# A pipelined vision layer on one core: written-out steps, a rank from the comparison's own sums, and a mixing product in four row strips

### What does this kernel compute?

```python
# mixing products: five low-rank products, R = 32
xp = tanh((x + delta * mu0) @ W_x0.T).reshape(B, T, 5, R)
mus = einsum('blnr,hnr->blnh', xp, W_x2.reshape(HID, 5, R)) + x_bias
g = (x + delta * mus[:, :, 4]) @ W_g.T          # the fifth; r, w, k, v use the others

# token choice: T = 256 tokens, C = 128 kept
gate = sigmoid(token_inputs @ Wg)
_, idx = top_k(gate, C)
attn_in = take_along_axis(token_inputs, idx, axis=1)
...                                              # attention over the chosen tokens gives o
out = zeros_like(token_inputs).at[b, idx].set(o * gate_sel)
```

### Which lines change?

The loop is gone: every step is written out. STEP is rotated and reordered, and most lags are shifted to match. The comparison also sums itself along each token's row (`accum_out`), so `beaten` says how many tokens a token beats; `pick` is then one VectorE comparison of `beaten` with a constant row, in place of the four transposes and the copy. `slot_of` and the rank matmul stay, for the scatter. The fifth mixing product becomes four matmuls of 256 columns, each in a row strip and a PSUM bank of its own, with one activation for `low_g` ahead of them and four half-wide VectorE products behind. The window DMAs signal in two halves, and the next load is issued ahead of them.

```diff
 def run_steps(eng, units, stages):
-    first, last = min(map(lag, STEP)), units + max(map(lag, STEP))
-    start = max(map(lag, STEP)) + 1
-    turns = max(0, (units - start) // 2 - 1)
-    ...
-    for s in range(first, min(start, last)):
-        step(None, 0, s)
-    if turns:
-        with eng.Fori(0, turns) as i:
-            step(i, 2, start)
-            step(i, 2, start + 1)
-    for s in range(start + 2 * turns if turns else min(start, last), last):
-        step(None, 0, s)
+    for s in range(min(map(lag, STEP)), units + max(map(lag, STEP))):
         for stage in STEP:
+            u = Unit(None, 0, s - lag(stage))
+            if 0 <= u.first < units and stage in stages:
                 stages[stage](u)
@@ STEP, around sum1, o_turn, key, rank and pick
-    ... (DEPTH, "sum1"), (SCAN, "near1"), (SCAN, "level2"), (DEPTH, "o_turn"), (SCAN, "logit"),
-    (FRONT, "turn"), (SCAN, "near2"), (DEPTH, "y"), (SCAN, "level3"), (DEPTH, "key"), (MIX, "v"), (DEPTH, "rank"), ...
-    (DEPTH, "slot"), (DEPTH, "scatter"), (SCAN, "near"), (MIX, "low"), (DEPTH, "pick"), ... (DEPTH, "select"), ...
+    (DEPTH, "rank"), ... (DEPTH, "pick"), (DEPTH, "scatter"), (SCAN, "near"), (MIX, "low"), (MIX, "add1"), (DEPTH, "slot"),
+    (SCAN, "level5"), (DEPTH, "select"), ... (FRONT, "norm2"), (SCAN, "logit"),
+    (MIX, "v"), (DEPTH, "sum1"), (SCAN, "level3"), (FRONT, "turn"), (DEPTH, "o_turn"), (DEPTH, "key"), (DEPTH, "y"),
@@ ScalarE
-                for n in range(2):
-                    last = s.activation(low_g[:, n * N // 2:(n + 1) * N // 2], mix.bank(u, M_LOW(1))[n * FC * R:(n + 1) * FC * R, 0:N // 2], ACT.Tanh)
-                last.then_inc(mix.drain(u, M_LOW(1)), 1)
+                s.activation(low_g[:], mix.bank(u, M_LOW(1))[:, 0:N // 2], ACT.Tanh).then_inc(mix.drain(u, M_LOW(1)), 1)
-            def pick_stage(u):
-                copy(u, depth, D_PICK, pick[:].rearrange("p j s -> p (j s)"), readers=...)
@@ VectorE
-                    last = w.scalar_tensor_tensor(before[:, j], keys_t, sel(u, key)[:, j:j + 1], earlier[:, j % 2], ALU.subtract, ALU.is_lt)
+                    last = w.scalar_tensor_tensor(before[:, j], keys_t, sel(u, key)[:, j:j + 1], earlier[:, j % 2], ALU.subtract, ALU.is_lt, accum_out=beaten[:, j:j + 1])
+            def pick_stage(u):
+                dve.wait_ge(*depth.drained(u, D_KEY))
+                ...
+                w.tensor_tensor(pick[:], view(beaten_by, 0, [[0, NT], [1, C]]), view(beaten, 0, [[1, NT], [0, C]]), ALU.is_equal).then_inc(pick_ready.sem, 1)
+            def gate_mus(u):
+                for f in range(FC):
+                    for n in range(2):
+                        k, half = M_GATE(f, n), slice(n * N // 2, (n + 1) * N // 2)
+                        wait_banks(dve, Slots.filled, (mix, u, k), (mix, u, M_R))
+                        w.scalar_tensor_tensor(mixed[0][:, f, half], mix.bank(u, k)[:, 0:N // 2], x_bias(NMIX - 1, f), delta[:, f, half],
+                                               ALU.add, ALU.mult).then_inc(mix.drain(u, k), 1)
@@ TensorE
-                        if i == NMIX - 1:
-                            rows = slice(f * R, (f + 1) * R)
-                            lhs, rhs = w_x2g[rows], low_g[rows]
-                        mm(out[:], lhs, rhs, start=True, stop=True).then_inc(mix.fill(u, k), 1)
+            def gate_mus(u):
+                parts = [(f, n) for f in range(FC) for n in range(2)]
+                outs = enter(u, mix, *[M_GATE(f, n) for f, n in parts], needs=[(mix, u, M_LOW(1))])
+                for (f, n), out in zip(parts, outs):
+                    rows = STRIPS[FC * n + f]
+                    mm(out[:, 0:N // 2], w_x2g[rows], low_g[rows], start=True, stop=True).then_inc(mix.fill(u, M_GATE(f, n)), 1)
-            def pick_stage(u):
-                turn4(u, depth, D_PICK, lambda j: slot_of[:, j * P:(j + 1) * P], needs=[(depth, u, D_RANK)])
             def select(u):
                 pe.wait_ge(*xn2_ready.done(u))
-                out = enter(u, depth, D_SEL, needs=[(depth, u, D_PICK)])
+                pe.wait_ge(*pick_ready.done(u))
+                out = enter(u, depth, D_SEL)
@@ constants
+        "beaten_by": np.broadcast_to(T - 1 - np.arange(C), (P, C))
@@ SyncE, after the gray image is ready
+                if not opens(u):
+                    wait_banks(sp, Slots.filled, *[(front, back(u, 1), F_EDGE(r, 1)) for r in range(T // P)])
+                    load(nxt)
                 for img in range(1 if opens(u) else IMG):
                     fill_window(sp, img)
-                    load(nxt)
```

More of the change, by code:

```diff
@@ L184 @@
 M_MUS = lambda i, f: ("mus", i, f)
+M_GATE = lambda f, n: ("gate", f, n)
 M_R, M_W1, M_K = "r", "w1", "k"
@@ L194 @@
 S_OUT = lambda img: ("out", img)
-D_KEY, D_RANK, D_PICK, D_SEL, D_Q, D_K, D_V, D_OT, D_Y = "key", "rank", "pick", "sel", "q", "k", "v", "o_turn", "y"
+D_KEY, D_RANK, D_SEL, D_Q, D_K, D_V, D_OT, D_Y = "key", "rank", "sel", "q", "k", "v", "o_turn", "y"
 D_SCORE = lambda n: ("score", n)
@@ L206 @@
 STEP = [
[L207 to L214, removed]
@@ L215 @@
-    (DEPTH, "k"), (DEPTH, "peak0"), (DEPTH, "peak1"), (DEPTH, "peak2"), (DEPTH, "q"), (FRONT, "edge0"), (FRONT, "edge1"), (DEPTH, "score0"),
-    (SCAN, "level7"), (DEPTH, "score1"), (SCAN, "av0"), (DEPTH, "peak3"), (SCAN, "av1"),
+    (DEPTH, "rank"), (SCAN, "near3"), (MIX, "shift"), (MIX, "add0"), (SCAN, "near4"), (SCAN, "level4"), (DEPTH, "pick"), (DEPTH, "scatter"),
+    (SCAN, "near"), (MIX, "low"), (MIX, "add1"), (DEPTH, "slot"), (SCAN, "level5"), (DEPTH, "select"), (MIX, "mus0"), (DEPTH, "gate"),
@@ new lines @@
+    (SCAN, "keep"), (SCAN, "level6"), (FRONT, "edge0"), (DEPTH, "k"), (DEPTH, "q"), (MIX, "mus1"), (SCAN, "level7"), (DEPTH, "peak0"),
+    (DEPTH, "peak1"), (DEPTH, "score0"), (SCAN, "av0"), (DEPTH, "score1"), (DEPTH, "peak2"), (SCAN, "av1"), (FRONT, "gray"), (MIX, "r"),
+    (SCAN, "gnorm0"), (DEPTH, "v"), (DEPTH, "peak3"), (SCAN, "gnorm1"), (MIX, "mus4"), (FRONT, "edge1"), (DEPTH, "top0"), (SCAN, "o_turn"),
+    (FRONT, "norm"), (DEPTH, "aug0"), (MIX, "k"), (MIX, "w1"), (SCAN, "out"), (MIX, "add4"), (SCAN, "spread"), (MIX, "w2"), (DEPTH, "cross0"),
@@ new lines @@
+    (DEPTH, "top1"), (SCAN, "diag"), (SCAN, "norm"), (DEPTH, "aug1"), (SCAN, "level0"), (DEPTH, "exp0"), (DEPTH, "exp1"), (SCAN, "near0"),
+    (MIX, "g0"), (DEPTH, "value0"), (DEPTH, "cross1"), (SCAN, "level1"), (SCAN, "norm2"), (DEPTH, "sum0"), (SCAN, "near1"), (DEPTH, "exp2"),
+    (MIX, "g1"), (SCAN, "near2"), (SCAN, "totals"), (DEPTH, "exp3"), (DEPTH, "value1"), (SCAN, "level2"), (FRONT, "norm2"), (SCAN, "logit"),
+    (MIX, "v"), (DEPTH, "sum1"), (SCAN, "level3"), (FRONT, "turn"), (DEPTH, "o_turn"), (DEPTH, "key"), (DEPTH, "y"),
@@ L222 @@
     (MIX, "low"): [M_LOW(0), M_LOW(1)], (MIX, "mus0"): [M_MUS(i, 0) for i in range(NMIX - 1)], (MIX, "mus1"): [M_MUS(i, 1) for i in range(NMIX - 1)],
-    (MIX, "mus4"): [M_MUS(4, f) for f in range(FC)],
+    (MIX, "mus4"): [M_GATE(f, n) for f in range(FC) for n in range(2)],
     (MIX, "r"): [M_R], (MIX, "w1"): [M_W1], (MIX, "w2"): [M_W2(n) for n in range(2)], (MIX, "k"): [M_K], (MIX, "v"): [M_V(0), M_V(1)],
@@ L226 @@
     (SCAN, "diag"): [S_DIAG], (SCAN, "o_turn"): [S_TR(0), S_TR(1)], (SCAN, "out"): [S_OUT(0), S_OUT(1)],
-    (DEPTH, "key"): [D_KEY], (DEPTH, "rank"): [D_RANK], (DEPTH, "pick"): [D_PICK], (DEPTH, "select"): [D_SEL], (DEPTH, "q"): [D_Q], (DEPTH, "k"): [D_K], (DEPTH, "v"): [D_V],
+    (DEPTH, "key"): [D_KEY], (DEPTH, "rank"): [D_RANK], (DEPTH, "select"): [D_SEL], (DEPTH, "q"): [D_Q], (DEPTH, "k"): [D_K], (DEPTH, "v"): [D_V],
     (DEPTH, "o_turn"): [D_OT], (DEPTH, "y"): [D_Y], (DEPTH, "scatter"): [D_SCAT(0), D_SCAT(1)],
@@ L238 @@
 SHIFT = {
[L239 to L245, removed]
+    (FRONT, "gray"): -1, (SCAN, "diag"): -1, (SCAN, "level0"): -1, (SCAN, "level1"): -1, (SCAN, "level2"): -1, (SCAN, "level3"): -1,
+    (SCAN, "near0"): -1, (SCAN, "near1"): -1, (SCAN, "near2"): -1, (SCAN, "spread"): -1, (SCAN, "totals"): -1, (DEPTH, "key"): -1,
+    (DEPTH, "scatter"): 1,
 }
@@ L259, in run_steps @@
 def run_steps(eng, units, stages):
-    first, last = min(map(lag, STEP)), units + max(map(lag, STEP))
-    start = max(map(lag, STEP)) + 1
-    turns = max(0, (units - start) // 2 - 1)
-    def step(i, per, first):
+    for s in range(min(map(lag, STEP)), units + max(map(lag, STEP))):
         for stage in STEP:
-            u = Unit(i, per, first - lag(stage))
-            inside = i is not None or 0 <= u.first < units
-            if inside and stage in stages:
+            u = Unit(None, 0, s - lag(stage))
+            if 0 <= u.first < units and stage in stages:
                 stages[stage](u)
-    for s in range(first, min(start, last)):
-        step(None, 0, s)
-    if turns:
-        with eng.Fori(0, turns) as i:
-            step(i, 2, start)
-            step(i, 2, start + 1)
-    for s in range(start + 2 * turns if turns else min(start, last), last):
-        step(None, 0, s)
 def build(nc, a, units):
@@ L295, in build @@
```

(69 more changed lines are left out.)

### What does the profiler show before the change?

The page is one execution under the profiler, slowest core; times in us unless marked ns, Lnnn a source line. Parts: engine busy times, 40 slices in busy tenths (PEclk is TensorE's granted clock), DMA queues, the critical chain, the costliest instruction groups (busy, mean ns, idle before and its releaser), DMA issues.

```text
span 2213.3 us, 81145 instructions
## 1 busy us (share of the span) xinstructions
PE 1952.9 (88%) x32640; PEld 1293.4 (58%) x32640; DVE 1607.7 (73%) x3077; ACT 1254.8 (57%) x2305; POOL 1062.4 (48%) x1073
## 2 busy tenths in 40 slices
PE   1579998998999999898998999899898989999976
PEld 0246665665656666565666656566565656666655
DVE  0387887787768777777887868778676887787742
ACT  1356665665656556555665656566565655565541
POOL 2465455445545444544554545544554555455400
PEclk9799999999999999999999999999999999999987
DMA  4221112222111222211122211222211122210000
GB/s 143 76 77 49 62 61 67 70 70 61 39 59 54 71 70 70 61 32 59 62 70 71 61 40 51 62 70 70 62 45 55 55 69 70 70 33 12 12 12 20
DMA packets 129046, 128.61 MB, mean 58 GB/s; under 512 B 9196, under 2 KB 127660, under 8 KB 128684
## 3 DMA queue, kind: packets, MB, share of 16 engines
q1 hardware_dynamic: 126152, 120.76, 17.6%
q10 hardware_dynamic: 2532, 2.58, 0.4%
HBM read 53.45 MB, written 16.78 MB: 32 GB/s over the span
## 4 chain that ended last, share of the span: by engine, by line
PE 70%; issue 9%; DVE 8%; ACT 5%; POOL 5%; DMA 1%; SPq 1%; ACTq 1%; DVEq 0%; POOLq 0%
PE ring_psum L1105 9%; PE ring_psum L1228 6%; PE ring_psum L1085 5%; PE ring_psum L1263 5%; PE ring_psum L1156 5%; PE ring_psum L1129 4%; PE ring_psum L1302 3%; PE ring_psum L1093 3%; PE ring_psum L1211 3%; PE ring_psum L1181 3%; PE ring_psum L1254 3%; PE ring_psum L1344 3%; PE ring_psum L1271 3%; PE ring_psum L1289 2%; PE ring_psum L1323 2%
## 5 line engine op out<-in xcount | busy, mean ns | idle before, releaser
L539 POOL TENSOR_TENSOR mixed<-mixed,xT 128x512 f32<-128x512 f32 x320 | 404.9, 1299 | 597.8 <-DVE mixed L886 597.8
L919 DVE TENSOR_TENSOR r_heads<-r_heads,totals 128x1024 f32<-128x1024 f32 x192 | 271.3, 1413 | 0.0
L886 DVE SCALAR_TENSOR_TENSOR mixed<-ring_psum,vecs,delta 128x512 f32<-128x512 f32 x320 | 219.2, 743 | 49.8 <-PE ring_psum L1129 49.5
L1010 DVE TENSOR_REDUCE peak<-ring_psum 128x4 f32<-128x512 f32 x256 | 161.6, 684 | 118.5 <-PE ring_psum L1302 118.5
L917 DVE TENSOR_TENSOR rk<-rk,totals 128x256 f32<-128x256 f32 x192 | 127.4, 664 | 79.5 <-PE ring_psum L1197 55.6
L1085 PE MATMUL ring_psum<-window,band 102*32 102x512 f32 x1024 | 121.4, 616 | 49.9 <-DMA window<-gray 49.9
L607 ACT ACTIVATE xn<-h,rstd 128x256 f32<-128x256 f32 x256 | 132.5, 589 | 44.4 <-POOL rstd L499 44.4
L1289 PEld LDWEIGHTS ring_psum<-vA,AT 128*32 128x32 f32 x8192 | 88.7, 110 | 96.3 <-issue 92.5
L1197 PE MATMUL ring_psum<-r_heads,rk 128*32 128x64 f32 x5632 | 128.9, 228 | 15.4 <-DVE r_heads L919 14.4
L591 ACT ACTIVATE AT<-ring_psum 128x512 f32<-128x512 f32 x256 | 132.2, 603 | 14.4 <-PE ring_psum L1323 13.9
L570 POOL TENSOR_TENSOR o_var<-o_var,eps 128x8 f32<-128x8 f32 x64 | 13.0, 203 | 248.8 <-DVE o_var L947 248.8
(11 more groups left out here) (141 smaller groups left out, 4711.2 us busy)
## 6 DMA issues: line engine op xcount, KB each, us to landing
x_in<-in_x SPq DMA_DIRECT2D x192, 256.0 KB, 4.5
window<-gray SPq DMA_DIRECT2D x252, 102.0 KB
window<-gray SPq DMA_DIRECT2D x252, 99.0 KB
out_h<-h SPq DMA_DIRECT2D x64, 256.0 KB, 2.1
window<-gray SPq DMA_DIRECT2D x126, 3.0 KB
window<-gray ACTq DMA_DIRECT2D x4, 102.0 KB
window<-gray ACTq DMA_DIRECT2D x4, 99.0 KB
w_g<-in_w_g SPq DMA_DIRECT2D x1, 256.0 KB
```

What stands on the lines that cost most here:

```text
L539: g.tensor_tensor(m, m, sel(u, xT)[:, f, :, 1:T + 1], ALU.add).then_inc(mixed_ready.sem, 1)
L886: w.scalar_tensor_tensor(mixed[i % (NMIX - 1)][:, f], mix.bank(u, k)[:], x_bias(i, f), delta[:, f], ALU.add, ALU.mult).then_inc(mix.drain( ...
L919: w.tensor_tensor(r_right, r_right, view(t, at, [[0, NH], [2, blocks], [0, H]]), ALU.mult).then_inc(decayed.sem, 1)
L1010: w.tensor_reduce(view(peak, img * FC * P + 2 * DH * g, [[P, FC], [DH, 2]]), scores, AX.X, ALU.max).then_inc(depth.drain(u, D_SCORE(n)), 1)
```

### What were the times without the change?

| what | before |
|---|---|
| time, median of 3 (lowest to highest) | 2217.58 us (2210.35 to 2223.85) |
| profiled execution: time, span | 2215.32 us, 2213.3 us |
| mean granted TensorE clock | 0.966 |
| TensorE busy | 1952.9 us (88%) |
| VectorE busy | 1607.7 us (73%) |
| ScalarE busy | 1254.8 us (57%) |
| GpSimd busy | 1062.4 us (48%) |
| share of TensorE in the chain that ended last | 70% |
| TensorE idle before a projection (L1105), no wait shown | 49.6 us in 12 gaps |
| TensorE idle before the transposes of o_att (L1093) | 24.2 us in 31 gaps |
| VectorE, slot_of from the rank bank, 128x512 | 750 ns each |
| instruction queues | 5.26 MB |
| instructions executed | 81145 |

### What was predicted before the run?

The prediction took TensorE to bound the steady part. From 2217.6 us it took 80 for the loop, 39 for TensorE's lost work and 20 for waits, and added 10 for VectorE: 2088.6, predicted as 2089 us, range 2045 to 2135.

### Faster or slower?

Change in run time: -6.5%.

| | before | after |
|---|---|---|
| time, median of 4 (lowest to highest) | 2216.76 us (2210.35 to 2223.85) | 2073.68 us (2068.89 to 2079.30) |
| profiled execution, span | 2213.3 us | 2067.1 us |
| TensorE busy / idle in the span | 1952.9 / 260.4 us | 1891.6 / 175.5 us |
| VectorE busy | 1607.7 us | 1624.6 us |
| ScalarE busy | 1254.8 us | 1229.7 us |

The ratio is 0.9355, 95% interval 0.9317 to 0.9392: 143 us faster. Of the 146 us that the profiled span lost, TensorE's busy time gives 61 and its idle time 85.

A forecast was written before the change was run, and what follows sets the result against it.

The forecast's parts named there:

- TensorE bounds the steady part: Steady part of the kernel: TensorE is busy 88% of the span and the chain of waits runs through it.
- The loop gives 80 us: Loop of 13 turns: written out, a turn's two steps take 124.4 instead of 130.5 us, giving back about 80 us.
- Instruction traffic stays as it is: Instruction loading: writing out the steps adds no traffic, since the loop body was loaded at each turn anyway.
- The way to 2290 us: Written-out steps: each stalls for instructions, 68 instead of 65.25 us per step; chance of slower by over 0.5% 0.03.
- The fifth product in four strips saves 18 us: Fifth mixing product on TensorE: 36.3 us in two row strips should take about half in four, 18 us less.
- The pick transposes are worth 21 us: Pick on TensorE: its transposes take 21.0 us over the run, and removing them saves that on the bounding engine.
- VectorE's 10: VectorE's added comparison and half-wide products: some 30 us more work, mostly hidden, charged as 10 us.
- The order gives 20 us by covering two waits: Waits before the key's and attention output's transposes, 21.0 and 24.2 us: more matmuls ahead of them, 20 us credited.

### Why the prediction came out right: the loop was the cause, and the misses in the smaller terms cancelled

The forecast was 2089 us in a range of 2045 to 2135; measured were 2073.7 us. The main cause of the 143 us is the loop. With its steps written out and nothing else changed, the kernel before fell from 2223.2 to 2120.9 us (ratio 0.955), which is 102 us. With everything of the change except its order of stages the time was 2108.1 us, 13 us less, and with the new order as well it is 2073.7, another 34 us. These three parts add up to 149 and not to 143, because the kernel before took 2223 us beside these runs and 2217 beside the kernel after. The forecast had 80, 29 and 20 us for them.

**TensorE bounds the steady part: held.** It was busy 88% and is busy 92%, and the chain runs through it for 83% instead of 70%. With the fifth product at full width VectorE had 20 us less to do, and the kernel was not faster for it (2073.9 us).

**The loop gives 80 us: the mechanism held, the term was 22 us short.** The forecast read 4.3 us of standstill at the head of a turn and a slow k projection behind it, took a turn as 130.5 us and two written-out steps as 124.4. Both sizes were a little off. A turn that begins with a pause takes 131.1 us on average (385.13 to 1827.39 us, 11 turns), and two steps written out in the same order take 123.5 (506.07 to 1493.86 us for 16 steps, 61.7 each). The 61.4 us that the forecast took for an early written-out step (257.55 to 318.93 us) is the first step of the loop's first turn, ahead of which nothing jumps back. It is luck that it came out close to a written-out step. There are 12 pauses for 13 turns, at 7.6 us each 92 of the 96 us by which the profiled span became shorter. In that span 48 us are the pauses themselves and 42 us busy time of the same matmuls, whose mean granted clock rose from 0.966 to 0.983. In the new order the loop costs about the same: 88 us for 12 turns, 11 of them behind a jump back, from two kernels that differ in nothing else (2334.2 and 2246.4 us).

**Instruction traffic stays as it is: held.** The instruction queues moved 5.26 MB before and 4.98 MB after, and no step stalls as the loop did: the longest gap of TensorE without a cause shown is 2.4 us. The way to 2290 us that the forecast named, a stall in every written-out step, did not come.

**The fifth product in four strips saves 18 us: wrong, no saving shows.** Its own rows fell by 13.0 us (36.3 to 23.3), but with two strips put back into the new kernel it took 2073.9 us, against 2073.7 with four. The step that failed was to take a group's rows for a gain in the span: with two strips TensorE as a whole was busy only 3.7 us longer.

**The pick transposes are worth 21 us, less a share of VectorE's 10: mis-sized, and tied to the order.** Put back into the new kernel they cost 45 us: 27 us of busy TensorE and 18 us of gaps, most of which nothing explains. In the old order pick, strips and the earlier load together gave only about 13 us, where the forecast had 29. VectorE's added rows are 41 us (22.2 for pick, 10.7 for the accumulator reads, 8 for the half-wide products) and not 30. In the old order its busy time is 41 us above that of the kernel before, in the new one only 17, because other operations of VectorE take less time there.

**The order gives 20 us by covering two waits: right in kind, short in size.** With the old order and the rest of the change the kernel took 2108.1 us, 34 us more. The waits for the key and for o_att went from 45.2 us to nothing, and 16.6 us came back as longer waits for o_attT and oT.

**What the forecast did not see:** the new order depends on a change in what ScalarE waits for before it makes the gray image of the next unit: the window moves of the unit before, and no longer its edge matmuls. With that wait and the place of the next load as before, the new kernel took 2246.4 us, 173 us more, and slower than the kernel before. ScalarE then waited 172 us in all for the edge matmuls, and TensorE 104 us for a copy of ScalarE's behind it; in the old order the same wait shows no cost.

So the forecast's total was better than its parts, and that is luck: it had 22 us too little for the loop and 14 too little for the order, and 16 us too much for pick and strips. What fills the pause behind a jump back was not tried and stays open.

### What carries over to other kernels?

Where the bounding engine pauses once a turn, price the turn and not the pause. Here 4 us of standstill cost 8 us, because the engine works at a lower clock behind it. Count the pauses, too: they stand behind the jumps back, one fewer than the turns. A wait that is in nobody's way in one order can cost 170 us in another, so when stages are reordered, ask of every wait whether what it waits for still comes earlier. A matmul group's rows are not a price: more strips shortened the rows by 13 us and the kernel by nothing that shows.

### What did the runs show of the hardware?

- A loop's jump back is far dearer than its branch. The Trainium skill ("Advanced Engine Details and Errata", section "Control Flow Timing") puts a compare-and-branch at about 108 ns. A jump back costs much more here than such a branch alone: 3.8 to 4.3 us of standstill on TensorE in the kernel before, and 8.0 to 8.5 us of the kernel's time in the two orders. What fills it was not tested.
- The larger instruction queue of the profile, q8, moved 4.60 MB in 281 packets, 16.4 KB each, in the kernel before, and 4.31 MB in 263 when only its loop was written out, so the loop saved no fetching. The same page (section "ISA Cache") gives lines of 16 KB, with which these packets agree.
- In the new kernel with gray's old wait, a pause of 3.7 us is followed by the lower clock: four matmul records of the k projection took 3.08 us instead of 1.88, at a granted clock of 0.65 from 1078.4 to 1082.0 us. Behind the loop's pause in the kernel before it is 0.50 from 1829 to 1831 us, and 1.00 again from 1833 us on. The Trainium skill ("TensorE: Matmul & The Clock Gate", Part 1) has the array at 1.2 GHz when it has been idle and at 2.4 GHz otherwise, and the trace agrees.
- Some VectorE operations changed their duration with their place alone. The product that writes oT, 128x512, has a median of 742 ns before and 1644 ns after; the key's 128x4 operation went from 615 to 170 ns. With the old order and everything else of the change they take 742 and 615 ns, so the order alone brings these differences. In the step looked at, the slow one (1.66 us) ran beside a GpSimd operation on 128x512 tiles:

```profile
1051.78 1.27 POOL L529 TENSOR_TENSOR mixed<-mixed,xT 128x512 f32<-128x512 f32 x1
1051.94 1.66 DVE L895 SCALAR_TENSOR_TENSOR oT<-rk,vecs 128x512 f32<-128x512 f32 x1
```

The cause was not tested.
